# A two-layer transformer kernel on eight cores: first stacks through DRAM, layer end in token halves, Silu by tanh

## The chip, the cores and the metric

One Trainium2 chip, all 8 of its cores. Two cores share each of the four sequences: both compute the whole first layer for it, and each computes half of the query blocks of the second. Nothing is exchanged between cores. The metric is the device time of the slowest core in microseconds (us), median of the runs.

## The reference, cut to what matters

```python
x = L0_attn_x                                    # (4, 1024, 128)
# layer 0
xn = layernorm(x)
a  = ln(xn, g1, b1)
attn = window_attention(a)  @ Wp_a + bp_a        # 16 heads of 8, window of 128, softmax
ssm  = linear_attention(a)  @ Wo_s + bo_s        # elu features, causal
x1 = xn + (attn + ssm) @ Wo + bo
h  = ln(x1, gm, bm)
s  = x1 + gelu(h @ W1 + b1m) @ W2 + b2m
f  = layernorm(gelu(xn @ ternary(W_fc).T)) @ ternary(W_proj).T
x  = x + s * silu(f)
# layer 1
xn = layernorm(x)
s  = causal_attention(xn, wq, wk, wv, wo)        # 16 heads of 64
g  = fp4(silu(fp4(xn) @ fp4(w_gate).T) * (fp4(xn) @ fp4(w_up).T)) @ fp4(w_down).T
x  = x + s * silu(g)
```

`fp4` rounds blocks of 16 numbers to an eight-value grid times a scale.

## The kernel before, in words

Everything of a sequence stays in SBUF. Each engine has its own instruction list, written out by hand (`block.sync` for the SP queue, `block.gpsimd` for POOL, then ScalarE = ACT, VectorE = DVE, TensorE = PE); they meet on semaphores, and nothing is reordered. A table `JOBS` names, for each product of the first layer, which engine drains it from PSUM and in which of four two-bank PSUM pairs it lies; `begin(name)` makes PE wait until the pair's last user is drained. `turn(n, ...)` is n matmuls of bf16 zeros (`spin`), which compute nothing.

**Start.** LayerNorm of x, transposes, projections qa, ka, ks, qs (PE), then xnT, v0, v1. ACT rounds qa and ka to q_hi and k_hi (L680), DVE makes the remainders q_lo and k_lo (L989). The window attention reads them interleaved: partition 4c+piece of `qst` or `kst` holds row c of one piece, for four groups of heads. SP copies them there from SBUF to SBUF, one DMA for each piece and group (`stack`, L438): 24 DMAs for the first 256 tokens, then 24 for the other 768. PE runs 66 filler matmuls while it waits for the first 24.

**Window stage.** 32 units of four heads, four units to a block of 128 tokens. Unit k: PE scores, DVE mask and maximum (L1024, L1025); seven units later (`LAG`) PE makes the transposed scores, ACT exponentiates, POOL masks, PE multiplies by the values. After each block the maxima are split by DVE (L1037, L1038) and transposed by PE (L1341). Units up to 14 each have 6 filler matmuls, later ones 1. Unit 8 is the first that needs the second 24 DMAs.

**End of the first layer.** After the linear attention PE makes sumT, the transposes fT_0 to fT_3 of the normalized hidden values with `mixed` after fT_0, `ffn` (64 matmul passes), hT, the four w1 products, `mlp` (64 passes), the weight products G of layer 1 (L781 drains them), and the transposes x1T. DVE adds and normalizes: `center` is five steps (L908 to L917), then POOL takes the power -0.5 (`rstd`, L495). POOL meanwhile rounds the weights to fp4: `fp4_step(0, n)`, n = 0 to 17, each instruction over 1120 columns; rstd(3) stands ahead of n = 3, rstd(4) ahead of n = 10. ACT applies Silu to `ffn` (L769) and Gelu to w1 (L775).

**Layer 1.** A loop over 16 heads, one behind in the second half: PE makes scores(i, 0..3) in three passes of hi and lo pieces, DVE the row maxima (L1164), ACT the Exp (L795), PE transposes the probabilities of head i-1 (L1617), ACT and DVE split them (L803, L1181), PE multiplies by the values, and transposes the reciprocal sums (L1627, once a head). The gated product is spread over the heads (`X_AT`): transposed weights at the ends of heads 1 to 3, the transposed rounded input ("xqT", L1678) at 4, gate and up products with Silu on ACT (L838) and the product on DVE (L1201) at 5 to 8, the rounded product's transposes at 13 to 15. `fp4_parts` on ACT (L852, L853) starts POOL's rounding of the input (part 1) at head 2, of its results (parts 2 and 3) at heads 7 and 10. Each part is again 18 POOL instructions.

## Time and profile before

| | us |
|---|---|
| median of 3 runs (lowest, highest) | 475.52 (475.24, 476.57) |
| the profiled execution's own time | 474.3 |
| its span, slowest core (core 0) | 472.2 |
| fastest core's span (core 5) | 461.1 |
| PE busy | 397.6 (84%) |
| DVE busy | 276.2 (58%) |
| ACT busy | 240.7 (51%) |
| POOL busy | 233.6 (49%) |

Times in the rows are from the span's start. A busy PE is a PE with a matmul under way, at whichever clock it was granted. "PEclk" 1.00 is 2.4 GHz and 0.50 is 1.2 GHz. An instruction's time on DVE and POOL contains its waiting for the memory port, so the same instruction can show several durations.

### The profile page before, as it was taken

The page shows a single profiled execution, that of the slowest core. Times are in us where ns is not written, and L with a number is a line of the kernel's source. Part 1 is how long each engine was busy: PE and PEld are TensorE (multiplying, and loading weights), DVE is VectorE, ACT ScalarE, POOL GpSimd, SP SyncE. Part 2 cuts the span into 40 slices and gives each one's busy share as a digit, 9 for nine tenths or more (in the row PEclk, how much of TensorE's full clock was granted, in tenths as well). Part 3 has the DMA queues.
Part 4 walks back from the last instruction along what each step waited for, and adds up shares of the span by engine and source line. Part 5 has one row for each costly group of instructions (what it writes and reads, how often), then busy time and mean ns, then how long its engine had stood idle before and what let it go on. Part 6 is the DMA issues. An engine that isn't in the chain of part 4 may idle for free.

```text
span 472.2 us, 8255 instructions; the slowest of 8 cores (461.1 to 472.2 us)
## 1 busy us (share of the span) xinstructions
PE 397.6 (84%) x3317; PEld 304.9 (65%) x3317; DVE 276.2 (58%) x488; ACT 240.7 (51%) x434; POOL 233.6 (49%) x197
## 2 busy tenths in 40 slices
PE   0298879999979968786477999989998999999985
PEld 0266546777745645656455888867776787878864
DVE  3444933677145765876425666646566667766643
ACT  1262123466635556351033667647687766656653
POOL 7594013476733304795799108910008982994000
PEclk9999955999989999999567999989999999999999
DMA  7112500000081000000000000000000000000000
GB/s 197 54 28 64 152 26 2 1 3 3 1 240 32 3 1 1 1 0 1 1 0 0 1 1 0 1 0 2 0 1 1 2 0 2 1 0 1 0 2 22
DMA packets 6133, 10.06 MB, mean 21 GB/s; under 512 B 1296, under 2 KB 4432, under 8 KB 5712
## 3 DMA queue, kind: packets, MB, share of 16 engines
q1 hardware_dynamic: 5520, 8.34, 6.4%
q10 hardware_dynamic: 576, 1.20, 0.9%
q8 instruction: 26, 0.43, 0.4%
q14 instruction: 11, 0.09, 0.1%
HBM read 6.13 MB, written 0.26 MB: 14 GB/s over the span
## 4 chain that ended last, share of the span: by engine, by line
PE 59%; DVE 13%; ACT 8%; POOL 7%; issue 5%; SPq 4%; DMA 2%; DVEq 0%; ACTq 0%; POOLq 0%
PE pair L1239 50%; PE pair L1617 6%; SPq L438 4%; ACT probs L795 2%; POOL fp_w L618 2%; DMA xs<-x 1%; POOL st L495 1%; DVE tmp L913 1%; PE pair L1627 1%; ACT L795 1%; PE pair L1266 1%; PE pair L1341 1%; ACT pt_hi L803 1%; DVE probs L1102 1%; DVE nm L1164 1%
## 5 line engine op out<-in xcount | busy, mean ns | idle before, releaser
L1181 DVE TENSOR_TENSOR pt_lo<-pair,pt_hi 128x512 fp32r<-128x512 f32 x80 | 53.9, 689 | 41.8 <-ACT pt_hi L803 41.8
L803 ACT ACTIVATE pt_hi<-pair 128x512 fp32r<-128x512 f32 x80 | 46.1, 596 | 54.6 <-PE pair L1617 54.6
L1164 DVE TENSOR_REDUCE nm<-pair 128x1 f32<-128x1024 f32 (+1 forms) x64 | 52.2, 816 | 15.0 <-PE pair L1239 15.0
L795 ACT ACTIVATE probs<-pair,nm 128x1024 f32<-128x1024 f32 (+1 forms) x64 | 50.7, 792 | 8.5 <-DVE nm L1164 8.5
L1239 PE MATMUL pair<-pt_hi,vhl 128*128 128x256 f32 (+2 forms) x128 | 49.6, 404 | 2.6 <-DVE pt_lo L1181 2.6
L1239 PE MATMUL pair<-x_hi,y_hi 128*128 128x512 f32 x96 | 42.9, 447 | 9.9 <-DVE y_lo L1158 5.4
L602 POOL TENSOR_TENSOR fp_a<-fp_a,qsc 128x704 f32<-128x704 f32 (+2 forms) x4 | 5.9, 1485 | 84.7 <-DVE qsc L937 56.6
L1617 PE MATMUL pair<-cst,probs 128*128 128x128 f32 x320 | 46.2, 276 | 0.9 <-DVE hh L1201 0.9
L618 POOL TENSOR_SCALAR fp_w<-fp_a 128x704 f32<-128x704 f32 (+2 forms) x20 | 43.2, 2160 | 1.8
L712 ACT ACTIVATE probs<-pair 128x1024 f32<-128x1024 f32 x28 | 28.7, 1024 | 27.4 <-PE pair L1239 27.4
L1239 PE MATMUL pair<-pt_lo,vhl 128*128 128x256 f32 (+2 forms) x128 | 40.8, 324 | 0.0
L1617 PEld LDWEIGHTS pair<-cst,probs 128*128 128x128 f32 x320 | 38.6, 143 | 2.2 <-issue 1.0
L1239 PE MATMUL pair<-x_hi,y_lo 128*128 128x512 f32 x96 | 35.8, 373 | 0.0
L1239 PE MATMUL pair<-x_lo,y_hi 128*128 128x512 f32 x96 | 35.7, 372 | 0.0
L561 POOL TENSOR_SCALAR_AFFINE_SELECT probs<-probs 128x512 f32<-128x512 f32 x32 | 20.3, 634 | 28.3 <-ACT probs L709 28.3
L1024 DVE COPY_PREDICATED pair<-cst,pair 128x512 f32<-128x512 int32 x28 | 19.3, 690 | 23.5 <-issue 23.5
L1239 PE MATMUL pair<-spin 128*128 128x256 bf16 x180 | 30.6, 303 | 2.3 <-DVE val L1011 2.3
L559 POOL TENSOR_SCALAR_AFFINE_SELECT probs<-probs 128x512 f32<-128x512 f32 x28 | 17.8, 634 | 24.6 <-ACT probs L712 24.6
L1239 PEld LDWEIGHTS pair<-pt_hi,vhl 128*128 128x128 f32 x128 | 24.5, 191 | 8.1 <-DVE pt_lo L1181 4.1
L1239 PEld LDWEIGHTS pair<-x_hi,y_hi 128*128 128x128 f32 x96 | 19.2, 200 | 15.6 <-ACT probs L795 5.4
L1102 DVE TENSOR_TENSOR probs<-pair,cst 128x512 f32<-128x512 f32 x24 | 15.1, 683 | 21.1 <-PE pair L1239 21.1
L1239 PEld LDWEIGHTS pair<-pt_lo,vhl 128*128 128x128 f32 x128 | 24.3, 190 | 4.0 <-issue 3.3
(270 smaller groups left out, 964.7 us busy)
## 6 DMA issues: line engine op xcount, KB each, us to landing
wts<-wtab SPq DMA_DIRECT2D x1, 1216.0 KB, 13.0
hw<-head_w SPq DMA_DIRECT2D x1, 1024.0 KB, 5.7
wo<-wo_t SPq DMA_DIRECT2D x2, 512.0 KB, 10.3
qst<-q_hi SPq DMA_DIRECT2D x8, 96.0 KB, 2.3
kst<-k_hi SPq DMA_DIRECT2D x8, 96.0 KB, 2.3
cst<-ctab ACTq DMA_DIRECT2D x1, 523.0 KB, 9.1
xs<-x SPq DMA_DIRECT2D x1, 512.0 KB, 7.0
wv<-wv_t SPq DMA_DIRECT2D x1, 512.0 KB, 7.5
```

The source lines that it names most:

```text
L438: sp.dma_start(dst[piece:P:4, g, at].bitcast(F32), src[32 * g:32 * g + 32, at].bitcast(F32))\
L561: pool.affine_select(p[:, :, 1, :], p[:, :, 1, :], pattern=[[0, 4], [1, P]], base=0, channel_multiplier=-1, compare_op=ALU.is_ge, fill=zer ...
L618: flink(pool.tensor_scalar((fz0 if n == 3 else fz1)[:, 0:size], fa_, op, None, ALU.is_gt))
L712: act.activation(p[:, :, :, :].rearrange("p a h q -> p (a h q)"), S.rearrange("p a h q -> p (a h q)"), ACT.Exp, scale=WIN_SCALE)\
L795: act.activation(pb[i % 2][:, P_AT[j]:P_AT[j] + WIDTH[j]], scores_of(j), ACT.Exp, bias=nm1[:, i % 2, j:j + 1], accum_out=dn1[:, i % 2, j:j ...
L803: act.activation(pt_hi[n % NPT][:, P:5 * P], t_bank(p, g), ACT.Copy).then_inc(t_hi, 1)
L1024: link(dve.copy_predicated(S[:, :, P:2 * P], bcm(cst[:, C_JGT:C_JGT + P].bitcast(I32), 4), before))
L1102: dve.tensor_tensor(am[(4 * n + g) % 8], bank(g).rearrange("p (j r) -> p j r", j=GH), bcm(cst[:, C_KLE:C_KLE + P], GH), ALU.mult).then_inc ...
L1164: dve.tensor_reduce(nm1[:, i % 2, j:j + 1], scores_of(j), X, ALU.max, negate=True).then_inc(s_max, 1)
L1181: dve.tensor_tensor(pt_lo[n % NPT][:, P:5 * P], t_bank(p, g), pt_hi[n % NPT][:, P:5 * P], ALU.subtract).then_inc(t_lo, 1)
L1239: return pe.matmul(o, lhsT, rhs, start=start, stop=stop, **kw)
L1617: ins = pe.transpose(t_bank(p, g)[:, at:at + P], pb[p % 2][:, P_AT[j] + kb * P:P_AT[j] + (kb + 1) * P], ident)
```

## The change

On SP the 24 first copies become four stores to DRAM (q_hi, k_hi, q_lo, k_lo, each 128 partitions of 256 columns) and six loads that write all four groups at once; the other 24 stay, behind them. PE's 66 filler matmuls ahead of unit 0 go, the transposes of the key features move into unit 1, and DVE's query features move behind the maximum of unit 1; xnT is drained by ACT. At the layer's end `mixed` moves ahead of fT_0, `ffn` is made in two halves around hT, `mlp` in two halves of four token tiles with the four w1 blocks taken as they come, and everything of DVE behind it is done by halves with a statistic of its own for POOL; rstd(3) stands ahead of n = 2, the last two ahead of n = 9. PE has 60 filler matmuls ahead of x1T, ACT makes x_hi straight from PSUM. Silu(z) becomes z * (tanh(z/2) + 1) / 2 at `ffn` and in the four gate products; the last Silu stays. `fp4_parts(1)` moves from head 2 to head 1.

```diff
 # sync
+            def put(k, src):
+                sp.dma_start(half_rows[k], src[:, first].bitcast(F32)).then_inc(half_out[k], 16)
+            def get(k, dst, pieces, landed):
+                sp.wait_ge(half_out[k], 16)
+                for piece in pieces:
+                    sp.dma_start(dst[piece:P:4, :, first].bitcast(F32), half_rows[k].rearrange("(g c) n -> c g n", g=4))\
+                        .then_inc(landed, 16)
...
+            sp.wait_ge(split_hi, 1)
+            put(0, q_hi)
+            sp.wait_ge(split_hi, 2)
+            put(1, k_hi)
+            drained(sp, 0, "qa")
+            put(2, q_lo)
             sp.wait_ge(stack_zero, 2)
+            get(0, qst, (0, 2), first_in[0])
+            drained(sp, 0, "ka")
+            put(3, k_lo)
+            get(1, kst, (0, 1), first_in[1])
+            get(2, qst, (1,), first_in[2])
+            get(3, kst, (2,), first_in[3])
 # gpsimd
-                    if n == 3:
+                    if n == 2:
                         rstd(b, 3, st[:, 3, :], st[:, 2, :])
-                    if n == 10:
-                        rstd(b, 4, st[:, 3, :], st[:, 2, :])
+                    if n == 9:
+                        for h in range(2):
+                            rstd(b, 4 + h, st[:, 3, 4 * h:4 * h + 4], st[:, 2, 4 * h:4 * h + 4])
 # scalar
+                full("xnT")
+                act.activation(xnT[:, :], jflat("xnT"), ACT.Copy).then_inc(by_a.sem, 1)
...
+                act.activation(gate[:, :, :], jtiles("ffn"), ACT.Tanh, scale=0.5).then_inc(gate_tanh.sem, 1)
...
-                    if i == 2:
+                    if i == 1:
                         fp4_parts(1)
...
-                        act.activation(sg[:, int(name[2]) % 2, :], bank(4)[:, 0:FI], ACT.Silu).then_inc(x_by_a, 1)
+                        act.activation(sg[:, int(name[2]) % 2, :], bank(4)[:, 0:FI], ACT.Tanh, scale=0.5)\
+                           .then_inc(x_by_a, 1)
 # vector
+                    if i == 1:
+                        features(1, z1, z0, qf)
...
+                for h in range(2):
+                    ts = slice(4 * h, 4 * h + 4)
+                    full(f"mlp{h}")
+                    dve.scalar_tensor_tensor(tmp[:, ts, :], jtiles("mlp0")[:, ts, :], 0.5, gate[:, ts, :], ALU.mult,
+                                             ALU.mult).then_inc(by_v.sem, 1)
...
+                        link(dve.scalar_tensor_tensor(sg[:, t % 2, :], sg[:, t % 2, :], 1.0, bank(4)[:, 0:FI], ALU.add,
+                                                      ALU.mult))
+                        dve.scalar_tensor_tensor(hh[:, t, :], sg[:, t % 2, :], 0.5, bank(5)[:, 0:FI], ALU.mult, ALU.mult)\
+                           .then_inc(x_by_v, 1)
 # tensor
-                begin("ktok")
-                turn(16, jflat("ktok")[:, 0:2 * P])
...
-                turn(10, bank(6)[:, 0:2 * P])
...
+                begin("mlp0")
+                for h in range(2):
+                    for f in range(FB):
+                        if h == 0:
+                            drained(pe, b, f"w1_{f}")
+                        for t in range(4 * h, 4 * h + 4):
...
+                    end(ins)
...
+                begin("x1T_0")
+                turn(FILL_NORM, bank(4)[:, 0:2 * P])
                 pe.wait_ge(g_ready, 4)
+                for h in range(2):
+                    pe.wait_ge(*xn_ready(b, 4 + h))
...
```

## Rows read from the trace of the kernel before

**Rows 1.** The page's first line.

```profile
span 472.2 us, 8255 instructions; the slowest of 8 cores (461.1 to 472.2 us)
```

**Rows 2.** Timeline of core 0, the SP queue: first and second round of copies.

```profile
27.87 5.02 SPq L438 DMA_DIRECT2D qst<-q_hi  x8
44.20 5.09 SPq L438 DMA_DIRECT2D qst<-q_hi  x8
```

**Rows 3.** Timeline of core 0, PE: filler, block transposes, unit 8.

```profile
36.06 1.91 PE L1239 MATMUL pair<-spin 128*128 128x256 bf16 x16
54.45 0.63 PE L1341 MATMUL pair<-cst,probs 128*128 128x128 f32 x4 [1.54 <-DVE probs L1038]
62.06 0.58 PE L1239 MATMUL pair<-kst,qst 32*128 32x256 f32 x2 [3.77 <-DMA kst<-k_lo]
65.57 1.11 PE L1341 MATMUL pair<-cst,probs 128*128 128x128 f32 x4
80.06 1.11 PE L1341 MATMUL pair<-cst,probs 128*128 128x128 f32 x4
```

**Rows 4.** Stretches of core 0: us, busy PE, PEld, DVE, ACT, POOL, then PEclk.

```profile
72.00:80.00 8.00, 8.00 (x76) 5.62 (x72) 3.63 (x10) 2.32 (x3) 2.44 (x4) 0.50 0.01 3
228.00:236.00 8.00, 5.59 (x24) 5.06 (x24) 3.44 (x3) 1.06 (x1) 7.25 (x9) 0.50 0.00 1
308.00:312.00 4.00, 2.82 (x10) 2.36 (x10) 0.39 (x1) 0.60 (x1) 1.03 (x1) 0.68 0.00 0
```

**Rows 5.** The same two block transposes on core 1.

```profile
66.67 0.63 PE L1341 MATMUL pair<-cst,probs 128*128 128x128 f32 x4 [0.16 <-DVE probs L1038]
75.20 0.64 PE L1341 MATMUL pair<-cst,probs 128*128 128x128 f32 x4
```

**Rows 6.** Chain of waits, core 0: x1T, query transposes, first scores of layer 1.

```profile
229.03 1.98 PE pair L1266 x8
232.38 3.80 PE pair L1239 x16
240.43 3.15 PE pair L1239 x7
```

**Rows 7.** Timeline, core 0, PE: once-a-head transposes, heads 2, 3, 6, 7.

```profile
279.00 0.62 PE L1627 MATMUL pair<-cst,rd 128*128 128x128 f32 x4
291.38 0.62 PE L1627 MATMUL pair<-cst,rd 128*128 128x128 f32 x4
334.78 0.62 PE L1627 MATMUL pair<-cst,rd 128*128 128x128 f32 x4
349.38 0.62 PE L1627 MATMUL pair<-cst,rd 128*128 128x128 f32 x4
```

**Rows 8.** Timeline of core 0: last rounding of the weights (POOL), and xqT (PE).

```profile
254.60 2.57 POOL L622 TENSOR_TENSOR hh<-fp_y,fp_s 128x1120 f32<-128x1120 f32 x1
309.18 0.88 PE L1678 MATMUL pair<-cst,xa 128*128 128x128 f32 x4 [2.14 <-POOL xa L622]
```

**Rows 9.** DMA issues, whole kernel: count, KB each, us from issue to landing.

```profile
wts<-wtab SPq DMA_DIRECT2D x1, 1216.0 KB, 13.0
qst<-q_hi SPq DMA_DIRECT2D x8, 32.0 KB, 1.9
out<-xa SPq DMA_DIRECT2D x1, 256.0 KB, 2.3
```

**Rows 10.** Timeline of core 0, end of the first layer: DVE, POOL and PE.

```profile
188.96 4.11 POOL L606 TENSOR_SCALAR fp_y<-fp_a 128x1120 f32<-128x1120 f32 x1
190.18 3.78 DVE L913 TENSOR_TENSOR tmp<-sumT 128x1024 f32<-128x1024 f32 x1
200.93 7.13 PE L1239 MATMUL pair<-xaT,wts 128*128 128x512 f32 x16 [1.29 <-ACT xaT L771]
209.36 7.38 PE L1239 MATMUL pair<-wts,big 128*128 128x128 f32 x64 [1.30 <-ACT big L775]
```

**Rows 11.** Groups by line, ACT: table loads in layer 1.

```profile
L795 ACT ACT_TABLE_LOAD x5 | 6.4, 1283 | 0.1
```

More of the change, by code:

```diff
@@ L64 @@
 JOBS = (
-    [("xaT", "a", 0), ("qa", "v", 1), ("ka", "v", 2), ("ks", "a", 3), ("qs", "a", 0), ("xnT", "v", 1),
+    [("xaT", "a", 0), ("qa", "v", 1), ("ka", "v", 2), ("ks", "a", 3), ("qs", "a", 0), ("xnT", "a", 1),
      ("v0", "v", 2), ("v1", "v", 3),
-     ("ktok", "a", 0),
-     ("attT", "a", 2), ("linT", "a", 3), ("sumT", "a", 0), ("fT_0", "a", 1), ("mixed", "v", 2), ("fT_1", "a", 3), ("fT_2", "a", 0), ("fT_3", "a", 1),
-     ("ffn", "a", 3), ("hT", "a", 2)]
-    + [(f"w1_{f}", "a", (0, 1, 3, 2)[f]) for f in range(FB)] + [("mlp", "v", 0)]
-    + [("x1T", "v", 2)]
+     ("ktok", "a", 3),
+     ("attT", "a", 2), ("linT", "a", 3), ("sumT", "a", 0), ("mixed", "v", 2), ("fT_0", "a", 1), ("fT_1", "a", 3),
+     ("fT_2", "a", 0), ("fT_3", "a", 1), ("hT", "a", 2), ("ffn", "v", 3)]
+    + [(f"w1_{f}", "a", (0, 1, 3, 2)[f]) for f in range(FB)] + [("mlp0", "v", 0), ("mlp1", "v", 0)]
+    + [("x1T_0", "v", 2), ("x1T_1", "v", 2)]
 )
@@ L286, in program @@
         x1q = s0[:, 0:TQ, :]
+        half_rows = [nc.dram_tensor(f"half_rows_{name}", (P, 2 * P), F32, kind="Internal").ap()
+                     for name in ("q_hi", "k_hi", "q_lo", "k_lo")]
         pair = [ctx.enter_context(nc.psum_tensor(f"pair{i}", [P, 2, 512], F32)) for i in range(4)]
@@ L331, in program @@
         first_in = [sem(f"first_{name}_in") for name in ("q_hi", "k_hi", "q_lo", "k_lo")]
+        half_out = [sem(f"half_out_{name}") for name in ("q_hi", "k_hi", "q_lo", "k_lo")]
         stack_in = sem("stack_in")
@@ L458, in _ @@
+            drained(sp, 0, "ka")
[3 more added lines that the diff above has]
+            get(3, kst, (2,), first_in[3])
+            stack(qst, q_hi, 0)
+            stack(qst, q_hi, 2)
+            stack(kst, k_hi, 0)
+            stack(kst, k_hi, 1)
+            stack(qst, q_lo, 1)
+            stack(kst, k_lo, 2)
+            for arrived, n in zip(first_in, (2, 2, 1, 1)):
                 sp.wait_ge(arrived, 16 * n)
@@ L767, in _ @@
                     drain_fT(f)
-                full("ffn")
-                act.activation(gate[:, :, :], jtiles("ffn"), ACT.Silu).then_inc(by_a.sem, 1)
                 full("hT")
@@ L990, in _, with features @@
                                              (q_hi, k_hi)[k][:, :], ALU.add, ALU.subtract).then_inc(by_v.sem, 1)
-                for k, (pos_part, ee, ff) in enumerate(((z3, z2, kf), (z1, z0, qf))):
-                    if k:
-                        full("xnT")
-                        dve.tensor_copy(xnT[:, :], jflat("xnT")).then_inc(by_v.sem, 1)
+                def features(k, pos_part, ee, ff):
                     dve.wait_ge(*feat_exp(b, k + 1))
@@ L997, in _ @@
                        .then_inc(feat.sem, 1)
+                features(0, z3, z2, kf)
                 for k in range(2):
@@ L1156, in y_lo_part @@
+                dve.wait_ge(x_hi_ready, 2)
+                dve.tensor_tensor(x_lo[:, 512:L], bank(5), x_hi[:, 512:L], ALU.subtract).then_inc(x_lo_ready, 1)
+                dve.tensor_copy(xnT[:, 512:L], bank(5)).then_inc(by_v.sem, 1)
                 def y_lo_part(i):
```

142 lines of the change are left out of this document (72 added, 70 removed).

## The prediction

> **What bounds the kernel now.** The page's first line gives the slowest core, 472.2 us, and the fastest, 461.1 [rows 1]; the execution itself took 474.3. The chain of waits is PE for its largest part, so I read PE by stage, then what ended its idle time, then the granted clock.
>
> Ahead of the window stage the chain is SP's: eight copies take 5.02 us to issue, 0.63 each, and the second round begins only at 44.20 [rows 2]. Unit 8, which needs its last copy, starts at 62.06 after 3.77 us of idle PE [rows 3]. In the stretch behind it the granted clock is 1.2 GHz [rows 4]; two block transposes then stand 14.5 us apart [rows 3], on core 1 at 2.4 GHz 8.5 us [rows 5]. The end of the first layer is a chain of DVE and PE steps, with the first scores of layer 1 at 240.43, after PE work at half clock [rows 4, 6]. Layer 1 is PE-bound: 12.38 us a head, but 14.60 where a gate product lies [rows 7]; at head 4 PE idles 2.14 us for POOL's rounding [rows 8].
>
> **Part A, first stacks.** SP starts at 27.87 [rows 2]. At 0.64 an issue, three stores end at 30.8, and the two loads of q_hi, the k_lo store, and the loads of k_hi and q_lo at 34.6; the last load waits for k_lo's store (issued by 32.7, landed by 35.0). So SP has 10 issues instead of 24, and the second round starts near 35.6 instead of 44.20. A store to DRAM of 256 KB landed in 2.3 us, copies of 32 KB in 1.9 [rows 9]; I take 2.3 for either leg, the row of the same kind. Unit 8's last copy lands near 52.8 against 61.9: **-9.3**. The near bound is 1.9 a leg (-10). The far one is the 13.0 us of the largest load, behind others [rows 9]: 21 us later, +12. PE's first unit comes near 38; DVE's part of units 0 to 4 and the moved query features (1.6) put the first block transposes near 47.7 instead of 54.45 [rows 3], and PE would ask for unit 8 near 51.5: it idles some 1.2 us there instead of 3.77. The 66 fillers removed filled waiting and cost nothing; their cover is gone from the clock's side only. The key transposes and ACT's xnT copy stand in that wait too, as do POOL's memsets and ACT's value copies behind the later query features, both done before the first maxima are transposed.
>
> The Trainium skill (DMA: Bandwidth & Descriptors, on where the fixed cost goes) says that the semaphore waits for the write's receipt, which can be surprisingly long towards HBM. The row of the output store, 2.3 us, shows no such delay; the rival for it is below.
>
> **Part B, the clock there.** At 2.4 GHz a block is 6.0 us shorter [rows 3, 5]; units 8 to 14 are 1.75 blocks, of which the last part is back at the higher clock, so some 1.55 blocks: 9.3 us. Nothing gives 0, if a core still falls at the same place. PE now idles twice before unit 8 (about 2.7 us for the first maxima, 1.2 for the copies) and a gap of 1.54 at the first did no harm [rows 3], one of 3.77 did. The metric is the slowest of eight cores, which is the one that has most of this. I take a third, nearest to the row of the same stage at half clock: **-3**.
>
> **Part C, end of the first layer.** L913 takes 3.78 us because POOL's L606 holds the memory port (4.11 us, its own wait for L911 in it) [rows 10]; with rstd(3) ahead of n = 2 POOL waits there and L913 takes 1.23: xa is ready 2.5 earlier, near 196. `mixed` is earlier by fT_0's transposes (half of 1.98, which eight took at half clock [rows 6]), but DVE loses that to POOL's n = 1. The second half of ffn, 3.7 (half of 7.38 for 64 passes [rows 10]), now stands between hT and w1, so w1 starts near 200.8, as before (200.93). w1 ends 7.13 later; three of the four blocks of mlp0 (2.8) run while the last Gelu does, so mlp0 is full at 211.7 and mlp1 at 215.4, where mlp was at 216.74 (209.36 + 7.38). From there DVE needs two times about 4.6 us for half tiles instead of 10.4 in one, and two powers of 1.66 with one beside the other half; but POOL's compares and sums hold the port against the first half's add and mean until 218.3. x is normalized at about 228.4; before, at 229.0 [rows 6]. So halves gain 0.6 only.
>
> The rest is PE's clock. The 60 fillers, 1.91 us for 16 [rows 3], take 7.2 behind the weight products (218.9) and end at 226.1, when nothing waits for them; at 1.2 GHz they would take twice that and cost 4. With them, transposes and query transposes (1.98 and 3.80 at half clock [rows 6]) take 2.9 together and half of them lies ahead of the second half tile; the DVE copy of 1.23 between them leaves the path, as x_hi is made from PSUM. First scores near 232.9 instead of 240.43: **-7.5**. Bounds: -4.5 if the clock falls in the 2 us after the fillers, -9 if the port is free.
>
> The Trainium skill (SBUF — State Buffer, on the shared port pair) calls this port an exclusive lock held for a whole instruction. By bandwidth sharing instead, the half tiles would not wait and part C would be near -9; L913's 3.78 beside L606 speaks for the lock.
>
> **Part D, first head.** Seven score matmuls took 3.15 at half clock [rows 6]: 1.3 less at full; DVE and ACT bind the rest of head 0, and the gap of PE before head 1 stays, with its fall of the clock. **-1.3**; to -3 if it does not fall.
>
> **Part E, rounding one head earlier.** Part 1 starts at the end of head 2, 3.8 us after the transposes at 279.00 [rows 7], and PE gets it at 309.18, 2.14 us late [rows 8]: 26 us of POOL; then PE's clock was 0.68 over four us [rows 4], 1.7 us lost in all. Started one head (12.4) earlier, it has 9 us to spare: **-3.8**. It needs POOL's part 0, done at 257.2 before [rows 8]. After the change one step more of it follows the norm (2.1) and the norm is 0.6 earlier: 258.7, while ACT reaches the new wait, at the end of head 1, near 259. Behind that wait stand ACT's drain of w0 and head 2: each us of lateness costs one. Taken as 0, bounds 0 and +2.
>
> **Sum.** 9.3 + 3 + 7.5 + 1.3 + 3.8 + 5.3 = 30.2: span 442.0; with the 2.1 us around it 444.1; the median lay 1.2 above the profiled execution, so **445.3**.
>
> **Rivals.**
> - *The clock holds on all cores from unit 8 on* (for it: shorter idle there, and core 1 [rows 5]; against: the gap at the first maxima). B is -9.3: **439**.
> - *Halves bought nothing and the rounding binds*: the port makes DVE wait more, x1 is as late as before with the fillers behind it, and ACT waits 2 us for part 0. C -1.5, E -1.8: **453**. For it: POOL is busy 7.25 of 8 us there [rows 4].
> - *DRAM stores land late*, by the skill's rule: SP stands behind the wait, and all 24 later copies behind SP. With 2.3 us more a leg A is -4.7: **450**.
> - *Tanh reloads its table* each time: F is 0 or a little worse, **451**. The diff then does half of what it says.
> - *Slower: without the 66 fillers the clock falls before unit 0 and stays down in the window stage.* A block takes 14.5 instead of 8.5 us [rows 3, 5], 6.0 more; with B's 3 and the fillers of part C at half clock (4) the 30.2 are gone from the fourth further block on, and all five further blocks give 30: **482**. Against it: core 1 ran the same stage at the higher pace right behind its first block transposes [rows 5].
>
> **Chances.** Forecast 0.45; clock on all cores 0.25; halves and rounding 0.13; late stores 0.07; table reloads 0.06; slower 0.04. About 0.3% (1.4 us) is what a measurement of this kernel can tell from no change; only the last case and its neighbours lie there: faster 0.95, same 0.01, slower 0.04. The range goes from the clock rival with C and D at their good ends, 435, to the halves rival with a us or two of part F missing, 455.
>
> **What would show it.** Right: SP with 10 issues before the second round, unit 8 near 53; scores of layer 1 start 18 to 22 us earlier than 240.43 (A, B and C together); xqT without idle before it; heads 6 to 9 with 13.3 us between the once-a-head transposes and no table load between them. Wrong: a first unit after 42 (A), half clock in the rows from 50 to 75 on the slowest core as long as now (B is 0), PE at half clock behind the 60 fillers (C), ACT idle at the end of head 1 for POOL's part 0 (E), loads beside tanh (F).

## The result and the profile after

Four executions of the changed kernel took 445.19, 448.88, 451.98 and 473.69 us (median 450.43), four of the kernel before on the same chip 475.24 to 476.57 (median 475.82). The ratios leave out runs in which one die is slower at a lower clock, or which lie over 1.5% above the fastest of their kernel: here 473.69 and also 451.98, the profiled one. The ratio is 0.9392, 95% interval [0.9295, 0.9489], which on 475.52 makes 446.6. The prediction was 445.3, range 435 to 455.

The sum of the prediction was made against one profiled execution, so it is judged against one: 451.98 here, 474.3 before. In all that follows TensorE is PE and a stage is measured between two marks of PE on one core. The page's first line, first as it was after:

```profile
span 449.9 us, 8214 instructions; the slowest of 8 cores (437.2 to 449.9 us)
```

So 22.3 us are gone from the slowest core's span [rows 1], where the sum said 30.2. Core 0 is the slowest in both profiles and its marks can be set side by side:

| core 0, us | before | after | shift added | forecast |
|---|---|---|---|---|
| unit 8 starts | 62.06 | 55.55 | -6.5 | -9.3 (A) |
| last block-maximum transpose of the window stage | 121.59 | 116.48 | +1.4 | -3 (B) |
| linear stage's last transposes of tokens | 172.37 | 165.65 | -1.6 | 0 |
| first scores of layer 1 | 240.43 | 226.36 | -7.4 | -7.5 (C) |
| once-a-head transposes, head 1 | 266.61 | 254.07 | +1.5 | -1.3 (D) |
| the same, head 4 | 303.76 | 291.24 | 0.0 | 0 |
| the same, head 5 | 320.18 | 303.72 | -3.9 | -3.8 (E) |
| the same, head 9 | 379.69 | 357.45 | -5.8 | -5.3 (F) |
| end | 472.2 | 449.9 | 0.0 | 0 |

**Queue of the stacks.** Timeline of core 0, SP; columns are start, time to issue, queue, line, copy:

```profile
29.02 0.33 SPq L444 DMA_DIRECT2D half_rows_q_hi<-q_hi  x1
31.96 0.32 SPq L444 DMA_DIRECT2D half_rows_k_hi<-k_hi  x1
...
37.45 5.09 SPq L455 DMA_DIRECT2D qst<-q_hi  x8
42.58 6.02 SPq L455 DMA_DIRECT2D kst<-k_hi  x8
```

Ten issues stand ahead of the second round instead of 24, which begins at 37.45 and not at 44.20 [rows 2]. But SP starts 1.15 later than before [rows 2] and does not run through: k_hi's store stands at 31.96, 2.6 after q_hi's was issued, because k_hi is not there yet. The stores and loads through DRAM landed nearly as copies do; issues by queue, with KB each and the median time to landing:

```profile
half_rows_k_lo<-k_lo SPq DMA_DIRECT2D x1, 128.0 KB, 2.4
kst<-half_rows_k_lo SPq DMA_DIRECT2D x1, 128.0 KB, 2.8
```

**PE in the window stage.** Timeline of core 0, PE; start, busy, line, operands, count, and in brackets the idle time before it and what ended it:

```profile
49.92 0.63 PE L1380 MATMUL pair<-cst,probs 128*128 128x128 f32 x4 [0.96 <-DVE probs L1062]
...
55.55 0.38 PE L1280 MATMUL pair<-kst,qst 32*128 32x256 f32 x2 [1.78 <-DMA kst<-k_lo]
...
58.61 1.11 PE L1380 MATMUL pair<-cst,probs 128*128 128x128 f32 x4
...
73.10 1.11 PE L1380 MATMUL pair<-cst,probs 128*128 128x128 f32 x4
```

These answer to [rows 3]. The four transposes take 0.63 at 49.92 and 1.11 at 58.61 and 73.10: PE has dropped to half clock behind a stand of 1.78 us for unit 8's stacks, and two block transposes are 14.5 us apart, as before. The windows view (busy time of PE, PEld, DVE, ACT, POOL, then the granted clock) says the same, and answers to the first row of [rows 4]:

```profile
58.00:68.00 10.00, 10.00 (x82) 6.33 (x80) 3.90 (x8) 2.82 (x4) 1.89 (x4) 0.50 0.01 2
...
228.00:236.00 8.00, 7.13 (x35) 5.52 (x35) 4.54 (x6) 3.66 (x7) 7.75 (x4) 1.00 0.00 0
```

The last of these lines is the end of the first layer and the start of layer 1: 1.00 where [rows 4] had 0.50.

On core 3, where PE stood 1.35 us for unit 8, the clock fell too, but came back after some 6 us, and its two block transposes are 10.1 us apart:

```profile
56.00:62.00 6.00, 6.00 (x46) 3.73 (x46) 3.10 (x7) 1.79 (x3) 1.27 (x2) 0.50 0.01 3
```

New is half clock ahead of the first block transposes, which PE used to reach from its 66 fillers: between 38 and 54 us the granted clock falls to 0.50 for some 3 to 10 us on all eight cores (0.59 over 44 to 48 on core 0), before the change on two of eight. From unit 0 to the first block transposes it is now 8.9 to 10.6 us, and was 7.7.

**The layer's end.** Timeline of core 0, first DVE and POOL, then PE:

```profile
185.03 1.22 DVE L939 TENSOR_TENSOR tmp<-sumT 128x1024 f32<-128x1024 f32 x1
...
208.22 2.17 DVE L1175 TENSOR_SCALAR st<-st 128x4 f32<-128x4 f32 x1
211.16 2.94 DVE L1177 TENSOR_TENSOR tmp<-sumT 128x512 f32<-128x512 f32 x1
...
221.14 0.69 DVE L1184 TENSOR_TENSOR xn<-sumT,st 128x512 f32<-128x512 f32 x1 [0.90 <-POOL st L515]
```

```profile
207.01 3.36 POOL L638 TENSOR_SCALAR fp_w<-fp_a 128x1120 f32<-128x1120 f32 x1
210.45 3.10 POOL L632 TENSOR_TENSOR fp_z<-fp_z,fp_w 128x1120 f32<-128x1120 f32 x1
```

```profile
212.86 6.72 PE L1280 MATMUL pair<-spin 128*128 128x256 bf16 x60
220.38 1.13 PE L1280 MATMUL pair<-cst,xn 128*128 128x128 f32 x8 [0.80 <-DVE xn L1184]
226.36 0.47 PE L1280 MATMUL pair<-x_hi,y_hi 128*128 128x512 f32 x1 [1.50 <-DVE y_lo L1196]
```

The square that took 3.78 before [rows 10] takes 1.22. The first half's statistics pay for the port instead: a step on four numbers a partition, 0.17 us in the second half, takes 2.17, and ends as POOL's L638 ends. The fillers end just ahead of the last normalized half and PE stays at full clock. The forecast put the last xn at 228.4 and the scores at 232.9 with A and B left out; less the 6.7 us that core 0 is earlier by the end of the linear stage that is 221.7 and 226.2, against 221.83 and 226.36.

**The first heads.** Two instructions of DVE, which make scales for the rounding of the input, now stand in the chain of waits of core 0. Before, nothing of `qsc` stood in it. Timeline of core 0, DVE, then POOL beside it:

```profile
241.52 1.71 DVE L961 TENSOR_SCALAR qsc<-qsc 128x32 f32<-128x32 f32 x1
...
243.65 2.70 DVE L963 TENSOR_SCALAR qsc<-qsc 128x32 f32<-128x32 f32 x1
```

```profile
240.61 2.58 POOL L636 TENSOR_TENSOR fp_y<-fp_y,fp_w 128x1120 f32<-128x1120 f32 x1
243.27 3.05 POOL L638 TENSOR_SCALAR fp_w<-fp_a 128x1120 f32<-128x1120 f32 x1
...
249.04 2.59 POOL L642 TENSOR_TENSOR hh<-fp_y,fp_s 128x1120 f32<-128x1120 f32 x1
```

Both scale instructions, 32 columns wide, end as POOL's current instruction ends. In the kernel before they stood in the same place of DVE's queue; core 0, DVE:

```profile
256.96 0.25 DVE L935 TENSOR_SCALAR qsc<-qsc 128x32 f32<-128x32 f32 x1
...
257.64 0.24 DVE L937 TENSOR_SCALAR qsc<-qsc 128x32 f32<-128x32 f32 x1
```

POOL's part 0 was over there by 257.2 [rows 8]. Now it still has 10 us to run, since the first scores came 14.1 us forward and POOL's end only 5.5 (251.6 against 257.2).

**Heads with gate products.** Timeline of core 0, PE, which answers to the second of [rows 8] and to [rows 7]; then ACT's table loads on the same core:

```profile
294.34 0.60 PE L1739 MATMUL pair<-cst,xa 128*128 128x128 f32 x4
...
344.21 0.62 PE L1688 MATMUL pair<-cst,rd 128*128 128x128 f32 x4
357.45 0.62 PE L1688 MATMUL pair<-cst,rd 128*128 128x128 f32 x4
```

```profile
L673 ACT ACT_TABLE_LOAD x1 | 1.3, 1283 | 3.7 <-issue 3.7
L756 ACT ACT_TABLE_LOAD x1 | 1.3, 1283 | 0.0
L820 ACT ACT_TABLE_LOAD x1 | 1.3, 1283 | 0.0
L909 ACT ACT_TABLE_LOAD x1 | 1.3, 1283 | 0.0
```

xqT comes without idle time. The four heads with a gate product take 13.2 to 14.0 each, 53.7 together, and no load stands between the first Exp of layer 1 (L820) and the last Silu (L909), where there were five by Exp alone [rows 11]. At the first layer's end, on ACT of core 0, the tanh is followed by Gelu with no load between:

```profile
195.53 1.02 ACT L795 ACTIVATE gate<-pair 128x1024 f32<-128x1024 f32 x1 [2.37 <-PE pair L1280]
197.25 1.12 ACT L798 ACTIVATE big<-pair,vec 128x1024 f32<-128x1024 f32 x1 [0.70 <-PE pair L1280]
```

### The profile page after: what moved, and what is told of

The parts are those of the page before. It is cut to its first block, busy times and chain, and to the rows that moved or that the text cites. A ratio compares the mean times of both kernels' runs of the same rounds, so it can differ in the third digit from the quotient of the medians.

```text
span 449.9 us, 8214 instructions; the slowest of 8 cores (437.2 to 449.9 us)
## 1 busy us (share of the span) xinstructions
PE 391.5 (87%) x3299; PEld 301.1 (67%) x3299; DVE 285.3 (63%) x503; ACT 229.0 (51%) x426; POOL 233.8 (52%) x198
## 4 chain that ended last, share of the span: by engine, by line
PE 62%; DVE 19%; POOL 8%; ACT 4%; issue 3%; DMA 2%; POOLq 0%; DVEq 0%; ACTq 0%
PE pair L1280 52%; PE pair L1678 6%; POOL fp_w L638 2%; DMA xs<-x 2%; PE pair L1688 1%; DVE pair L1048 1%; DVE probs L1128 1%; DVE wmax L1049 1%; POOL fp_y L636 1%; PE pair L1380 1%; POOL st L515 1%; ACT probs L820 1%; DVE vhl L1225 1%; DVE nm L1202 1%; DVE tmp L1177 1%
## 5 line engine op out<-in xcount | busy, mean ns | idle before, releaser
L820 ACT ACTIVATE probs<-pair,nm 128x1024 f32<-128x1024 f32 (+1 forms) x64 | 50.7, 793 | 9.7 <-DVE nm L1202 9.7
L1280 PE MATMUL pair<-x_hi,y_hi 128*128 128x512 f32 x96 | 41.6, 433 | 5.5 <-DVE y_lo L1196 5.4
L638 POOL TENSOR_SCALAR fp_w<-fp_a 128x704 f32<-128x704 f32 (+2 forms) x20 | 43.6, 2178 | 1.8
L1280 PE MATMUL pair<-x_hi,y_lo 128*128 128x512 f32 x96 | 34.8, 363 | 0.0
L1280 PE MATMUL pair<-x_lo,y_hi 128*128 128x512 f32 x96 | 34.5, 359 | 0.0
L1280 PE MATMUL pair<-spin 128*128 128x256 bf16 x162 | 29.3, 317 | 0.7 <-ACT work L710 0.7
L1280 PE MATMUL pair<-negm,ones_r 32*128 32x256 f32 (+1 forms) x128 | 25.1, 385 | 0.2 <-DVE wmax L1049 0.2
## 6 DMA issues: line engine op xcount, KB each, us to landing
wts<-wtab SPq DMA_DIRECT2D x1, 1216.0 KB, 14.5
```

The costliest lines, as they stand in the source:

```text
L638: flink(pool.tensor_scalar((fz0 if n == 3 else fz1)[:, 0:size], fa_, op, None, ALU.is_gt))
L820: act.activation(pb[i % 2][:, P_AT[j]:P_AT[j] + WIDTH[j]], scores_of(j), ACT.Exp, bias=nm1[:, i % 2, j:j + 1], accum_out=dn1[:, i % 2, j:j ...
L1280: return pe.matmul(o, lhsT, rhs, start=start, stop=stop, **kw)
```

## The experiments

Twelve kernels, four at a time, each four on one chip with the kernel before beside them (medians 476.13, 476.07 and 475.69). Runs 1 to 4 and 9 to 12 also have the changed kernel on their chip (runs 1 and 9), runs 5 to 8 have not. The time of a kernel is that of its slowest of eight cores, and this one's cores differ by whether and where the clock fell, so each run is read in two ways: by its times, and by stage on all eight cores of its profile. Marks: M1, M2, M7 are the second, third and last block-maximum transposes of the window stage; s0 the first scores of layer 1; h1, h4, h5, h9 the once-a-head transposes of the table above. Medians over the eight cores, us:

| kernel | M1 to M2, long / of 8 | M7 to s0 | s0 to h1 | h4 to h5 | h5 to h9 |
|---|---|---|---|---|---|
| before | 3 / 8 | 118.8 | 26.0 | 16.4 | 59.5 |
| after | 3 / 8 | 110.1 | 27.8 | 12.5 | 53.7 |
| after, control 1 | 2 / 8 | 109.3 | 27.0 | 12.5 | 53.7 |
| after, control 2 | 4 / 8 | 109.9 | 26.9 | 12.5 | 53.7 |
| old stacks | 1 / 8 | 108.7 | 27.8 | 12.5 | 53.7 |
| Silu in the gate products | 4 / 8 | 109.9 | 26.2 | 12.5 | 59.5 |
| rounding from head 2 | 1 / 8 | 109.3 | 27.8 | 15.6 | 53.7 |
| no fillers at the layer's end | 3 / 8 | 112.2 | 26.7 | 12.5 | 53.7 |
| later scales | 4 / 8 | 109.9 | 22.9 | 12.5 | 53.7 |
| two filler groups in the window stage | 0 / 8 | 110.6 | 27.8 | 12.5 | 53.7 |
| later powers | 2 / 8 | 111.9 | 25.4 | 12.5 | 53.7 |
| fillers ahead of unit 8 | 0 / 8 | 109.9 | 27.0 | 12.5 | 53.7 |
| both | 0 / 8 | 109.8 | 23.7 | 12.5 | 53.7 |
| both, and the last powers earlier | 0 / 8 | 109.5 | 23.7 | 12.5 | 53.7 |

"Long" means 14.5 us from M1 to M2; the other cores have 8.5 to 10.1. From M1 to M2 the granted clock was 0.50 on every core with 14.5 us, 0.82 to 0.86 with 9.8 to 10.1, and 1.00 with 8.5 to 8.6.

**1. The changed kernel again.** 

> The changed kernel as it is, for the size of its own spread and as the base of the others. Theory: about 447 us in undisturbed runs, and by core the same stages as in the first profile of it: unit 8 at 53 to 56 us, scores of layer 1 start 14 us or more ahead of the kernel before on the same core, and 27.8 instead of 26.2 us from there to the transposes of head 1, where the two small DVE instructions of the rounding scales wait for POOL. Rival (the stage times of the first profile were one core's luck): these distances differ by more than 1.5 us.

Median 452.62 (447.77 to 476.36, 7 runs). In the profiled execution of 447.77 two cores had the long stretch and ended at 445.0 and 445.7, the six others between 435.9 and 439.7. So in this execution the worst core's time is set by its window stage, also after the change. The two scale instructions take 1.7 to 1.9 and 2.70 us on every core, but s0 to h1 is 27.8 on four cores and 26.1 to 26.2 on the four others: the 27.8 of the expectation was in part the luck of a core, as its rival said. What the cores differ in is the clock. On the 14 cores with 27.7 to 27.9 in the three profiles of the changed kernel it is low some 22 to 26 us behind the first scores (0.57 on core 0 of the first profile, 248.4 to 252.4 us); on the 10 with 26.1 to 26.2 it is full there (1.00 on core 5, 245 to 249).

**2. The old way of making the first stacks.**

```
-            put(0, q_hi)
...
-            get(3, kst, (2,), first_in[3])
+            stack0(qst, q_hi, 0, first_in[0])
+            stack0(qst, q_hi, 2, first_in[0])
...
+            stack0(kst, k_lo, 2, first_in[3])
```

Each of the six `stack0` is four copies, one for each group, as in the kernel before.

> The 24 first copies from SBUF to SBUF again, without the 66 filler matmuls; all else as changed. Theory (part A is issue time of SP): the second round of copies begins 7 to 9 us later than in the changed kernel, unit 8 with it, and the time is 6 to 9 us above it. Rival 1 (the clock decides): the idle PE of 8 us ahead of unit 0 puts it at 1.2 GHz for longer, 10 us or more above. Rival 2 (the wait moved elsewhere): under 3 us.

Median 458.95 (456.98 to 483.58), ratio 0.9617 [0.9563, 0.9671], which makes 457.3 on 475.52. Unit 0 starts at 44.0 to 46.1 on the eight cores (36.7 to 40.9 in all runs with the change), and where PE stands for unit 8's stacks it goes on at 59.9 to 62.3 instead of 51.8 to 56.8. On the core with the long stretch:

```profile
44.64 0.70 PE L1283 MATMUL pair<-kst,qst 32*128 32x128 f32 x8 [8.49 <-DMA kst<-k_lo]
...
61.28 0.58 PE L1283 MATMUL pair<-kst,qst 32*128 32x256 f32 x2 [2.96 <-DMA kst<-k_lo]
```

The seven cores without a long stretch end at 442.8 to 449.4 (median 444.6), against 435.9 to 439.7 (median 437.0) for the six of control 1: 7.6 us. On six of the eight cores PE stood over 1 us for unit 8 (1.01 to 2.96), and one of them has the long stretch. Part A is real, by its own mechanism, and nearer to the 6.5 measured on core 0 than to the 9.3 foretold.

**3. Silu back in the four gate products.**

```
-                        act.activation(sg[:, int(name[2]) % 2, :], bank(4)[:, 0:FI], ACT.Tanh, scale=0.5)\
+                        act.activation(sg[:, int(name[2]) % 2, :], bank(4)[:, 0:FI], ACT.Silu).then_inc(x_by_a, 1)
...
-                        link(dve.scalar_tensor_tensor(sg[:, t % 2, :], sg[:, t % 2, :], 1.0, bank(4)[:, 0:FI], ALU.add,
-                                                      ALU.mult))
-                        dve.scalar_tensor_tensor(hh[:, t, :], sg[:, t % 2, :], 0.5, bank(5)[:, 0:FI], ALU.mult, ALU.mult)\
+                        dve.tensor_tensor(hh[:, t, :], bank(5)[:, 0:FI], sg[:, t % 2, :], ALU.mult).then_inc(x_by_v, 1)
```

> Silu instead of tanh in the four gate products of layer 1, with one DVE instruction each as before; the layer's end keeps its tanh. Theory (the table load ahead of the next Exp is what is paid): eight loads come back, heads 5 to 8 take 1.3 to 1.7 us more each, 5.8 us in all. Rival 1 (both loads were on the path and DVE's added instruction ate one): 8 us or more. Rival 2 (the loads are hidden): under 2 us.

Median 457.18 (453.96 to 459.29, 4 runs). h5 to h9 takes 59.5 on every core, as before the change, against 53.7: 5.8 us, and no other stage moved. ACT's table loads in this run, by line:

```profile
L820 ACT ACT_TABLE_LOAD x5 | 6.4, 1283 | 0.1
L863 ACT ACT_TABLE_LOAD x4 | 5.1, 1283 | 0.1
```

Part F is real and lies in these four heads alone. The edit takes DVE's added instruction away together with the tanh, so the 5.8 are what is left after that instruction is paid.

**4. The input's rounding starts in head 2 again.**

```
-                    if i == 1:
+                    if i == 2:
                         fp4_parts(1)
```

> The rounding of the input starts at head 2 again. Theory: 3.9 us more, all of it between the once-a-head transposes of heads 4 and 5, with PE idle ahead of xqT and half clock behind. Rival (in the changed kernel POOL is late anyway, so the earlier start buys less): under 2 us more, or gained back at head 1 or 2.

Median 458.33 (450.39 to 461.40, 5 runs). h4 to h5 takes 16.4 on four cores, 14.8 on four, against 12.5, and the wait is back, here on core 1 (timeline of PE):

```profile
283.99 1.08 PE L1739 MATMUL pair<-cst,xa 128*128 128x128 f32 x4 [2.13 <-POOL xa L642]
```

The two values differ by 1.6, which is the half clock behind that wait: on the cores with 14.8 the wait is the same 2.1, and the four transposes take 0.63. Part E, the wait and its half clock, is shown.

**5. No fillers at the layer's end.**

```
-FILL_NORM = 60
+FILL_NORM = 0
```

> Against the changed kernel, only the 60 filler transposes between the halves of the first layer's end are taken out; every result is computed as before. Theory A (the fillers keep TensorE's clock): without them the clock row shows the half level at the first scores of layer 1, TensorE's transposes of xn and the first projections take up to double (xn's transposes 1.13 to about 2 us), and the first scores of layer 1 come 2 to 5 us later than 226.4; the total rises by 2 to 5 us. Theory B (the clock would have stayed up anyhow, since the MLP of the second half ends only just ahead): nothing moves, first scores within 0.5 us of 226.4 after taking off the shift of the linear stage.

Median 452.70 (449.12 to 454.79), ratio 0.9508 [0.9449, 0.9566]. Core 1, PE, then the windows around it:

```profile
209.20 2.05 PE L1280 MATMUL pair<-cst,xn 128*128 128x128 f32 x8 [6.09 <-DVE xn L1184]
```

```profile
206.00:210.00 4.00, 0.80 (x4) 0.83 (x5) 2.96 (x7) 0.00 (x0) 1.46 (x2) 0.67 0.00 0
210.00:214.00 4.00, 4.00 (x20) 4.00 (x20) 1.85 (x3) 0.75 (x2) 3.90 (x8) 0.50 0.00 0
```

Where the fillers stood PE is idle for 6.09 us, the granted clock falls to 1.2 GHz, and eight transposes take 2.05 instead of 1.13. M7 to s0 is 2 to 3 us longer than in the three profiles of the changed kernel, the low end of what theory A gave. The fillers keep the clock there and are worth about that; s0 to h1 gives 0.2 to 1.1 of it back. The ratio says more, 5.5 to 7 us over the changed kernel, and without the changed kernel on this chip it cannot be said whether the rest is this kernel's.

**6. The scales of part 1 one call later in head 1.**

```
-                    if i == 0:
+                    if i == 1:
                         dve.wait_ge(xnq_ready, 1)
                         fp4_scales(link, 1, xnq)
```

> Only VectorE's two scale instructions of part 1 of q and k go one unit pair later in head 1 (the second call of the side work in place of the first); POOL's order stays. Theory A (they sit in VectorE's queue waiting for the port that POOL's part 0 holds, and the evictions of the scores stand behind them): qsc and the second scale instruction shrink from 1.71 and 2.70 us to about 0.25 each, or at most the wait that is left, and the stretch from the first scores of layer 1 to the first once-a-head transposes goes from 27.8 us towards 26.2; the total falls by 1.5 to 2.8 us. Theory B (TensorE's half clock in that head sets the stretch, the waits of VectorE are idle time of an engine that is not the bound): the stretch stays 27.8 on the cores that show a half clock there. Theory C (part 1 now comes late for its own reader): the wait is back at the first scores of head 2, and the gain is given back there.

Median 446.44 (441.15 to 449.33, 5 runs), ratio 0.9311 [0.9249, 0.9373]. Core 4, DVE:

```profile
247.61 0.33 DVE L961 TENSOR_SCALAR qsc<-qsc 128x32 f32<-128x32 f32 x1
...
248.36 0.46 DVE L963 TENSOR_SCALAR qsc<-qsc 128x32 f32<-128x32 f32 x1
```

The two instructions take 0.33 and 0.46 instead of 1.71 and 2.70. s0 to h1 is 22.2 to 25.0 on the eight cores (26.1 to 27.9 in all three profiles of the changed kernel). The way from h1 to h4 becomes up to 1.0 longer (37.15 to 38.10), which is the most that theory C can claim. Both ways together have a median of 60.6, against 64.1 to 65.0 in the three profiles of the changed kernel: 3.5 to 4.3 less, more than the 1.5 to 2.8 expected. Theory B falls.

**7. Two groups of fillers in the window stage.**

```
+                    if k == 5:
+                        turn(20, bank(6)[:, 0:2 * P])
                     if block_at(k) is not None:
                         transpose_max(block_at(k))
+                    if k == 7:
+                        turn(16, bank(6)[:, 0:2 * P])
```

> Some filler transposes (20 ahead of the first block-maximum transpose and 16 ahead of the second's unit) are added in the window stage of layer 0, where TensorE stands waiting for VectorE. Theory A (the long half-clock stretch of the slowest core starts because TensorE is idle there; 8 us of the slowest core's time are this stretch): no core shows a stretch over 12 us there, first to second block-maximum transposes about 8.6 us apart on all cores, not 14.5, and the slowest core ends 7 to 9 us earlier, near 438 to 442 us. Theory B (the fall comes whatever is run, or comes from the work of the chip's other cores): 14.5 us on one to three cores as before, and the fillers cost what they take, 36 of some 60 to 110 ns, 2 to 4 us. Theory C (VectorE sets the time of the stage): cores without the long stretch neither gain nor lose over 0.5 us.

Median 446.63 (446.14 to 447.79), ratio 0.9385 [0.9357, 0.9413]. M1 to M2 is 8.6 on all eight cores, so theory A holds in its first half. Its second half does not: the slowest core ends at 445.7, hardly earlier. Core 0, PE:

```profile
50.06 3.98 PE L1280 MATMUL pair<-spin 128*128 128x256 bf16 x20
...
56.87 2.58 PE L1280 MATMUL pair<-spin 128*128 128x256 bf16 x22
```

The first group ran at half clock, 20 in 3.98 us, and in front of a transpose that DVE and ACT wait for; from unit 0 to the first block transposes the median rose from about 9 to 13.2 (10.8 to 14.4). The median core pays 4 us, so that one to four of them save 8. The two groups had to be told apart, which run 10 does.

**8. POOL's powers later.** `rstd` is one instruction of POOL, a power of -0.5 (L515); the expectation calls it VectorE's Newton steps, and no kernel here has such steps.

```
-                    if n == 2:
+                    if n == 3:
...
-                    if n == 9:
+                    if n == 10:
```

> VectorE's Newton steps of the first layer's end are put later: those of the first half after the fourth tile in place of the third, those of the last two after the eleventh. Everything else is as in the changed kernel. Theory A (the halves gain by the order of VectorE's queue: the first half's normalisation is ready early and its MLP runs under the second half's linear work): a wait of 1 to 3 us is back ahead of the first-half normalisation, and the first scores of layer 1 come 1 to 3 us later. Theory B (the gain lies in the halves of the MLP and POOL's chain, and VectorE has room): first scores within 0.5 us.

Median 451.73 (450.96 to 453.85), ratio 0.951 [0.9472, 0.9548]. The wait is where it was before the change [rows 10]; core 2, DVE:

```profile
173.82 3.78 DVE L939 TENSOR_TENSOR tmp<-sumT 128x1024 f32<-128x1024 f32 x1
```

This is the square ahead of the layer norm, so my expectation named the wrong place: it said the wait would be ahead of the first half's normalisation. (The tiles that it counts are the steps n of POOL's rounding; of the three powers the one that moves from n = 2 to 3 is the layer norm's, the two from 9 to 10 are those of the halves.) M7 to s0 is 1.8 to 2.6 us longer. But s0 to h1 is 25.3 to 25.4 on seven cores, 1.5 to 2.5 less than the medians of the changed kernel (core 1 has 28.3): POOL's part 0 now ends 21.6 us behind the first scores (240.4 against 218.8 on core 2), not 25.3 (251.6 against 226.4), and the scales of run 6 wait less. From M7 to h4 0.2 to 0.8 us are left. The ratio says more, 5 to 7 us over the changed kernel. The slowest core of the profile, core 1, shows some of it: its M7 to h4 is 176.9, against 174.7 to 175.3 on the slowest cores of the three profiles. The rest stays open, as in run 5, which was made on the same chip.

**9. Control for the last three.** 

> The changed kernel itself once more, as the control for the three runs beside it on this chip. Both theories: 446 to 453 us; one to three cores with the second half-clock stretch in the window stage, each of them a core on which TensorE stood over 1 us for the second round of stacks ahead of unit 8.

Median 448.78 (441.87 to 474.62, 6 runs), ratio 0.936 [0.9267, 0.9453]. Four cores have the long stretch, and on each PE stood 1.89 to 1.98 us for unit 8; on the four others it did not stand there at all. Core 7, PE:

```profile
54.02 0.38 PE L1280 MATMUL pair<-kst,qst 32*128 32x256 f32 x2 [1.89 <-DMA kst<-k_lo]
...
57.08 1.11 PE L1380 MATMUL pair<-cst,probs 128*128 128x128 f32 x4
...
71.56 1.11 PE L1380 MATMUL pair<-cst,probs 128*128 128x128 f32 x4
```

Over the eight profiles whose window stage is that of the changed kernel there are 64 cores. PE stood more than 1 us for unit 8 on 27 of them: 22 of these have the long stretch, four have 9.9 to 10.1 us from M1 to M2, one 8.6. Of the 37 others one has the long stretch, core 6 of run 5, and there the clock had been at 0.50 since 44 us, ahead of unit 8, and stayed there. In the kernel before and in run 2, PE stood over 1 us on eleven cores; all have 9.8 us or more, but only four of them the long stretch. So the fall follows the stand, and how long it lasts (some 6 us or over 20) is not settled by how long PE stood: 1.11 to 4.14 us go with a long stretch, 1.01 to 2.68 with a short one.

**10. Fillers ahead of unit 8 only.**

```
+                    if k == 7:
+                        turn(16, bank(6)[:, 0:2 * P])
                     if 0 <= k - LAG - 2 < NU:
```

> Of the two groups of fillers tried in the window stage only the second stays: 16 filler transposes right ahead of unit 8's work, where TensorE otherwise stands 0.3 to 2.9 us for the second round of stacks. Theory A (this stand is what starts the second half-clock stretch): no core shows first to second block-maximum transposes over 10.1 us apart; fillers at full clock take 16 x 0.11 = about 1.8 us, most of it inside the wait, so that the slowest core ends 6 to 9 us ahead of the control's slowest, near 440 us. Theory B (the stretch was stopped by the 20 fillers ahead of the first block-maximum transpose, which made unit 8 late enough to find its stacks): stretches of 14.5 us between the second and third of those transposes are back on one to three cores, time as the control's.

Median 444.07 (441.92 to 445.23, 6 runs), ratio 0.9351 [0.9301, 0.9400]. Core 7, PE (22, since six fillers of the kernel's own follow the 16):

```profile
53.20 2.58 PE L1280 MATMUL pair<-spin 128*128 128x256 bf16 x22
...
58.32 0.65 PE L1380 MATMUL pair<-cst,probs 128*128 128x128 f32 x4
...
66.87 0.64 PE L1380 MATMUL pair<-cst,probs 128*128 128x128 f32 x4
```

The stand is filled, the transposes keep 0.65, and 8.6 us lie between them on all eight cores. Theory B falls: the stretch stays away without the first group of run 7. In run 12, with the same fillers, PE still stood 1.24 us for unit 8 behind them on one core, and the clock did not fall (1.00 from 46 us on). The slowest core of the profile ends at 442.6 against 448.4 of the control, 5.8 less, just under the 6 to 9 expected; but the control's profiled execution (450.41) was the slowest but one of its six. On cores where PE was at half clock already the fillers cost up to 3.07, and 8 us of gain on four cores are not 8 us of the kernel. The ratios of this run and of the control are the same within their intervals; what the times show is that the runs no longer spread (441.9 to 445.2 against 441.9 to 450.4, with the 474.62 aside).

**11. Both.** Fillers ahead of unit 8 (10) and later scales (6).

> The 16 fillers ahead of unit 8 and the later scales of part 1 in head 1 together. Theory A (two separate places, one in the window stage and one in head 1): the gains add: 6 to 9 us and 3 to 5 us less than the control, 436 to 441 us. Theory B (the scales' gain comes only where the clock had fallen at the layer end): no more than the fillers' gain alone, within 1 us of that run.

Median 442.80 (439.19 to 454.33, 6 runs), ratio 0.9319 [0.9254, 0.9384]. The page's first line:

```profile
span 437.1 us, 8246 instructions; the slowest of 8 cores (434.3 to 437.1 us)
```

No long stretch, s0 to h1 22.2 to 25.0, and all cores within 2.8 us of each other. Against the control the slowest core of the profile is 11.3 us earlier; against run 10 it is 5.5. The gains add in the stages. In the times the profiles flatter them: this one is the fastest of six executions (439.19), the control's the slowest but one, and by the ratios the gain over the control is 2 us (443.1 against 445.1 on 475.52), inside the intervals.

**12. Both, and the last two powers one step of POOL earlier.** `n == 9` becomes `n == 8`.

> As the run with both, and VectorE's Newton steps of the last two tiles of the first layer's end one tile earlier. Theory A (their place in VectorE's queue has slack): within 0.5 us of the run with both. Theory B (the last xn waits for them): first scores of layer 1 about 0.5 to 1.5 us earlier, and the time with them. Theory C (they now make VectorE late for an eviction of the linear stage): 0.5 to 1 us slower.

Median 453.93 (440.06 to 489.58, 8 runs), ratio 0.9273 [0.9204, 0.9342]: the ratio rests on three executions, 440.06 to 440.53. M7 to s0 109.5 against 109.8: theory A, no difference. By their ratios on 475.52 runs 12, 6 and 11 are the lowest of the study, 441.0, 442.8 and 443.1, against 445.1 of the control; the intervals overlap, so that the times do not settle the order. What the stages show is that both edits do in one kernel what each does alone.

## Why the prediction was right, and where it was not

The direction and the range held, and the number lies 1.3 us below the 446.6 of the ratio. That is in part luck: against the profiled execution, for which the sum was made, it was 7.9 us too good (22.3 instead of 30.2), and that execution was slower than two of the other three. By its own signs it was not right in every part: the first scores were to come 18 to 22 us earlier and came 14.1, and its sign that B is 0, half clock behind unit 8 on the slowest core as long as before, is there. By its own steps:

- **A, -9.3, measured -6.5.** The mechanism was right (run 2), the term too big. SP began 1.15 later than in the profile of before; k_hi's store had to wait for its data, 0.7, where I let ten issues run through; and the eight issues of k_hi in the second round took 6.02 where they had taken 5.08. Those three make 2.8, all of the miss. The two DRAM legs, where I had seen the risk, took 1.8 to 2.8. (The two landing times that the prediction gives, 61.9 and 52.8, differ by 9.1; 9.3 is against the start of unit 8.)
- **B, -3, measured +1.4.** The step that failed is the third of the gain for a shorter idle time. Three cores of eight have the long stretch behind unit 8 before and three after. A shorter stand (1.78 for 3.77) was still a stand. The rival "clock holds on all cores" had the right place and the right price of a block, 6 us, and not its condition: 16 fillers fulfil it (run 10), earlier copies do not. Its 6 us of total were not seen: the ratios of run 10 and its control are 0.9351 and 0.936. The slow rival had half of its mechanism right: without the 66 fillers the clock does fall near unit 0, on all eight cores, but in the profile of the changed kernel it was back on all of them before unit 8. What fillers there would give was not tried.
- **C, -7.5, measured -7.4.** That is core 0. From the linear stage's last transposes to s0 the medians over the cores are 68.1 before and 59.5 after, 8.5 less: core 0 lost 1.2 to half clock behind those transposes (four products in 3.04 us that took 1.88 before), so the closeness is part luck. The last normalized half and the first scores came within 0.2 us of the working, with the waits for the port where it had them; w1 (195.32) and the end of mlp (209.50) came 1.2 and 0.8 later than worked out, and the halves hid it. Two parts of it were tried alone: the fillers 2 to 3 (run 5), the early powers 1.8 to 2.6 up to the first scores (run 8). For the fillers I had written 4 at half clock; without them the transposes themselves slowed, which is less. The halves of `ffn` and `mlp` and the x_hi taken from PSUM were not taken back alone, so their share is read from the timeline only.
- **D, -1.3, measured +1.5: the sign was wrong.** The full clock at the first scores did come (0.47 for the first matmul, 0.76 before). What I missed is that DVE's scales of part 1 and POOL's part 0 moved against each other. I had the end of part 0 right, 258.7 in the frame of before and 258.3 measured (251.6 + 6.7), and named a price for it, one us for each us of lateness, but put it on ACT's wait. ACT came some 6.2 us behind POOL (257.88 against 251.6) and never waited. The price fell on DVE, through the port, in two instructions that I did not cost because nothing in them was changed. Their wait is on all cores and about eats up the gain of the full clock, so that the cores without the late fall of the clock (run 1) take 26.1 to 26.2, as before; the cores with it, core 0 among them, take 1.6 more. Run 6 takes away 3.5 to 4.3 up to h4.
- **E, -3.8, measured -3.9.** Wait and half clock, both by run 4; four of its eight cores have the wait without the half clock, 2.3 us in all.
- The linear stage gave 1.6 us on core 0 that no part foresaw: PE was at half clock for 3.4 us there before, and not after. It is no effect of the change on all cores.

For the port the Trainium skill (SBUF — State Buffer, on the shared port pair) speaks of an exclusive lock that is held for a whole instruction. The traces agree three times: the square 3.78 or 1.22 by where POOL stands, the four-number step 2.17 or 0.17, and the scales 1.71 and 2.70 or 0.33 and 0.46, which end when POOL's instruction ends. By shared bandwidth a step of four numbers a partition would hardly have noticed; that is an argument, and no run tried it. Not every DVE instruction waits: the reciprocal between the two scales took 0.35 beside POOL's L638, as it did before the change, and the sum at 207.50 took 0.69 beside it, as in the second half.

What stays open: the part of the 5 to 7 us in the ratios of runs 5 and 8 that no stage shows; why one fall of the clock behind unit 8 lasts 6 us and another over 20; and why the clock falls late in this stage on some cores and not on others. A kernel in which POOL's part 0 runs first and the port is free in head 1 without moving the scales was not tried.

## What to carry to other kernels

When a change brings one engine's work forward, every pair of engines that share a port meets at a new place: list also the instructions that the change does not touch, and where the other engine's long row of instructions will stand when they come; a short instruction can cost ten times its own length there. A time that is the slowest of eight cores is bought at the worst core: look at all eight before giving a stage a share of the gain, and ask what starts the slow stretch, not how long the wait was that went. Fillers are worth their time only inside a wait; put in front of work that others wait for, they cost most cores what they save on a few.

## What the runs showed of the chip that was not expected

- Tanh needed no load of its own in either company: it stands beside Gelu in layer 0 and beside Exp in layer 1, and ACT loads a table only four times in the whole kernel (1283 ns each).
- Stores of 128 KB to DRAM landed in 1.8 to 2.4 us and their loads in 2.6 to 2.8, against 2.3 to 2.4 for copies of 96 KB within SBUF.
- Behind a stand of PE of 1.78 us for one transfer came a stretch at 1.2 GHz in which PE was busy all the time (10.00 of 10 us, granted clock 0.50, for more than 14.5 us); with 16 filler matmuls in the place of the stand, some 1.9 us of work at 2.4 GHz (22 took 2.58), none of the 24 cores of three profiles had it, against 23 of 64 without them.
